# Evicting the feed-forward matmuls with one VectorE instruction, in a macaron block on eight cores

### What is the reference?

```python
def ffn(x, weight):                       # x: layernorm(x)
    alpha = max(mean(abs(weight)), eps)
    w_q = clip(round(weight / alpha), -1, 1)
    beta = max(max(abs(x), axis=-1, keepdims=True) / 127, eps)
    x_q = clip(round(x / beta), -127, 127)
    return (x_q @ w_q) * alpha * beta     # weight 2048 x 2048

x = x + 0.5 * ffn(layernorm(x), W)
x = x + attn(layernorm(x))                # five projections, conv, scan
x = x + 0.5 * ffn(layernorm(x), W)
```

### Which lines change?

In `mm`, an evicted group was scaled by ScalarE from PSUM into `t1a` or `t1b`, and added to `bigB` by GpSimd. Now one VectorE instruction reads PSUM, scales, adds and writes `bigB`. The stores of the last block of each phase are issued from SyncE's queue instead of GpSimd's.

```diff
-                        tbuf = t1_[os % 2]
-                        E.act(lambda e, p=p, ctx=ctx, tb=tb, tbuf=tbuf:
-                              e.activation(
-                                  out=tbuf.t[:], in_=p.t[:], func=AF.Identity,
-                                  scale=sc8b(ctx, 9, tb)),
-                              reads=[p, sb8], writes=[tbuf])
-                        E.pool(lambda e, xo=xo, tbuf=tbuf: e.tensor_tensor(
-                            bigB[:, xo], tbuf.t[:], bigB[:, xo], ALU.add),
-                            reads=[tbuf, bB], writes=[bB])
-                E.dma("pool", lambda e, tsl=tsl, hof=hof: e.dma_start(
+                        E.dve(lambda e, p=p, ctx=ctx, tb=tb, xo=xo:
+                              e.scalar_tensor_tensor(
+                                  bigB[:, xo], p.t[:], sc8b(ctx, 9, tb),
+                                  bigB[:, xo], ALU.mult, ALU.add),
+                              reads=[p, sb8, bB], writes=[bB])
+                E.dma("pool" if k < NTF - 1 else "sp",
+                      lambda e, tsl=tsl, hof=hof: e.dma_start(
...
-                    E.dma("pool", lambda e, tsl=tsl: e.dma_start(
-                        out=zn_out.t[tsl, :].rearrange(
...
+                    E.dma("pool" if k < NTF - 1 else "sp",
+                      lambda e, tsl=tsl: e.dma_start(
+                          out=zn_out.t[tsl, :].rearrange(
...
```

More of the change, by code:

```diff
@@ L586, in mm @@
                                    hof + tb * D + (os + 1) * 512)
-                        tbuf = t1_[os % 2]
-                        E.act(lambda e, p=p, ctx=ctx, tb=tb, tbuf=tbuf:
-                              e.activation(
-                                  out=tbuf.t[:], in_=p.t[:], func=AF.Identity,
-                                  scale=sc8b(ctx, 9, tb)),
-                              reads=[p, sb8], writes=[tbuf])
-                        E.pool(lambda e, xo=xo, tbuf=tbuf: e.tensor_tensor(
-                            bigB[:, xo], tbuf.t[:], bigB[:, xo], ALU.add),
-                            reads=[tbuf, bB], writes=[bB])
-                E.dma("pool", lambda e, tsl=tsl, hof=hof: e.dma_start(
[L597 to L600, removed]
+                        E.dve(lambda e, p=p, ctx=ctx, tb=tb, xo=xo:
[5 more added lines that the diff above has]
+                      lambda e, tsl=tsl, hof=hof: e.dma_start(
+                          out=dst_hbm.t[tsl, :].rearrange(
+                              "(b p) d -> p b d", p=128),
+                          in_=bigB[:, hof:hof + 2 * D].rearrange(
+                              "p (b d) -> p b d", d=D)),
+                      reads=[bB], writes=[dst_hbm])
                 if with_ln2:
@@ L650, in mm @@
                               reads=[bB, sb8], writes=[stg_p[tb]])
-                    E.dma("pool", lambda e, tsl=tsl: e.dma_start(
-                        out=zn_out.t[tsl, :].rearrange(
[L653 to L656, removed]
+                    E.dma("pool" if k < NTF - 1 else "sp",
+                      lambda e, tsl=tsl: e.dma_start(
+                          out=zn_out.t[tsl, :].rearrange(
+                              "(b p) d -> p b d", p=128),
+                          in_=stg[:, 0:2 * D].rearrange(
+                              "p (b d) -> p b d", d=D)),
+                      reads=[stg_p[0], stg_p[1]], writes=[zn_out])
             return pre_mm, tr, mm
```

### Where does the old version spend its time?

The page is one execution under the profiler, slowest core; times in us unless marked ns, Lnnn a source line. Parts: engine busy times, 40 slices in busy tenths (PEclk is TensorE's granted clock), DMA queues, the critical chain, the costliest instruction groups (busy, mean ns, idle before and its releaser), DMA issues.

```text
span 3497.2 us, 28697 instructions; the slowest of 8 cores (3467.4 to 3497.2 us)
## 1 busy us (share of the span) xinstructions
PE 2230.2 (64%) x9541; PEld 970.0 (28%) x9734; DVE 1136.4 (32%) x1329; ACT 850.2 (24%) x881; POOL 361.5 (10%) x276
## 2 busy tenths in 40 slices
PE   0004444444509997995799999992977794555446
PEld 0001111111204443442344444440322231222112
DVE  2665333333000002554134444442100016333342
ACT  0122333333302122332243434341000003222221
POOL 0001111111200000000000000000000001221113
PEclk9997777776759998998899999996988896877777
DMA  5531111111362313424444444435244342111111
GB/s 134 203 133 60 61 60 61 60 60 61 94 123 62 76 50 67 91 61 95 115 65 75 62 74 64 73 55 158 96 101 102 97 133 102 48 73 72 49 48 49
DMA packets 252623, 290.33 MB, mean 83 GB/s; under 512 B 168001, under 2 KB 208961, under 8 KB 240193
## 3 DMA queue, kind: packets, MB, share of 16 engines
q0 software_dynamic: 145632, 116.40, 18.0%
q1 hardware_dynamic: 80690, 130.15, 11.8%
q10 hardware_dynamic: 26160, 41.95, 3.6%
HBM read 239.19 MB, written 98.57 MB: 97 GB/s over the span
## 4 chain that ended last, share of the span: by engine, by line
PE 53%; DMA 16%; DVE 13%; ACT 9%; issue 7%; POOL 1%; DVEq 0%; SPq 0%; ACTq 0%; POOLq 0%
PE pmm L837 10%; PE pmm L846 10%; PE pmm L915 8%; PE pmm L723 8%; PE pmm L775 8%; PE pmm L571 7%; DMA wg<-Wo 3%; DMA bigA<-s_zn 3%; DMA s_zn<-stg 2%; DVE stt L452 2%; DVE stt L455 2%; PE pmm L921 2%; ACT stg L441 2%; DMA bigB<-s_x 2%; ACT stg L447 2%
## 5 line engine op out<-in xcount | busy, mean ns | idle before, releaser
L571 PE MATMUL pmm<-bigA,wg 128*128 128x512 bf16 x1998 | 529.4, 426 | 442.5 <-ACT t1a L589 409.3
L571 PEld LDWEIGHTS pmm<-bigA,wg 128*128 128x128 bf16 x2048 | 214.2, 107 | 734.7 <-issue 556.0
L837 PE MATMUL pmm<-bigA,wg 128*128 128x512 bf16 x1568 | 358.5, 380 | 63.7 <-DMA bigA<-s_u 62.0
L915 PE MATMUL pmm<-wg,bigA 128*128 128x512 bf16 x1252 | 293.8, 388 | 141.3 <-DMA wg<-Wo 139.4
L846 PE MATMUL pmm<-bigA,wg 128*128 128x512 bf16 x1568 | 356.7, 379 | 1.7
L723 PE MATMUL pmm<-bigA,wg 128*128 128x512 bf16 x1255 | 277.8, 381 | 119.7 <-DMA bigA<-s_zn 118.0
L546 PE MATMUL ptrb<-identb,wg 128*128 128x128 bf16 x512 | 109.1, 232 | 351.5 <-DVE wg L551 174.7
L795 DVE SCALAR_TENSOR_TENSOR sc<-sc,vecs 128x2048 f32<-128x2048 f32 x60 | 141.1, 2351 | 529.6 <-ACT sc L789 525.4
L775 PE MATMUL pmm<-bigA,wg 128*128 128x512 bf16 x1254 | 279.2, 380 | 22.3 <-DMA wg<-Wr 19.1
L441 ACT ACTIVATE stg<-bigB 128x2048 bf16<-128x2048 f32 x32 | 61.1, 1909 | 694.7 <-DMA bigB<-s_x 601.8
L837 PEld LDWEIGHTS pmm<-bigA,wg 128*128 128x128 bf16 x1600 | 156.8, 98 | 252.7 <-issue 65.4
(11 more groups left out here) (117 smaller groups left out, 1793.6 us busy)
## 6 DMA issues: line engine op xcount, KB each, us to landing
bigB<-WfT SPq DMA_DIRECT2D x32, 1024.0 KB, 5.1
bigB<-xN SPq DMA_DIRECT2D x8, 2048.0 KB, 11.1
s_x<-bigB POOLq DMA_DIRECT2D x8, 2048.0 KB, 7.3
bigB<-s_x SPq DMA_DIRECT2D x8, 2048.0 KB, 7.7
out<-bigB POOLq DMA_DIRECT2D x8, 2048.0 KB, 7.7
wg<-Wa POOLq DMA_DIRECT2D x20, 640.0 KB, 9.3
wg<-Wi POOLq DMA_DIRECT2D x20, 640.0 KB, 7.8
wg<-Wl POOLq DMA_DIRECT2D x5, 2048.0 KB, 16.8
```

The costliest lines, as they stand in the source:

```text
L571: e.matmul(p.t[:], wg[:, xof + i * TB + tb * 128: xof + i * TB + tb * 128 + 128], bigA[:, i * D + os * 512: i * D + (os + 1) * 512], start ...
L837: E.pe(lambda e, off=off, c=c, pr=pr, k=k: e.matmul(pr.t[:], wg[:, off:off + 128], bigA[:, c * T + k * TT: c * T + (k + 1) * TT], start=(c ...
L915: E.pe(lambda e, c=c, tb=tb, p=p: e.matmul(p.t[:], bigA[:, c * T + tb * 128: c * T + tb * 128 + 128], wg[:, c * 512:(c + 1) * 512], start= ...
```

### How fast was the old version?

| | us |
|---|---|
| time, median of 2 runs | 3497.77 (3494.36 to 3501.17) |
| profiled execution | 3499.07 |
| its span, core 0 | 3497.2 |
| TensorE matmul busy | 2230.2 (64%) |
| VectorE busy | 1136.4 (32%) |
| ScalarE busy | 850.2 (24%) |
| GpSimd busy | 361.5 (10%) |
| idle of TensorE before L571, put down to ScalarE's L589 | 409.3 |
| GpSimd's adds L593, both buffers | 122.0 + 118.1 |

### What did the forecast say?

The prediction took a per-block ring through load, quantizing, transposes, matmuls, eviction and store, not TensorE, as the limit: 5.2 us more on fourteen blocks, 3498 + 73 - 2, or 3570 us, with 3525 to 3605 us eight times in ten.

### What happened to the run time?

New time over old: 1.0095, so slower.

The kernel became slower by about 1%: 3533.84 us against 3502.62 us (medians of all executions), ratio 1.0095 with a 95% interval of 1.008 to 1.0111. The direction was forecast, the size was not: 33 us were lost by the ratio (31 by the medians) where 72 were forecast. The time lies inside the range of 3525 to 3605 us, near its lower end; "slower by over 2%", the likeliest outcome by the forecast (0.53), did not come.

A forecast was written before the change was run, and what follows sets the result against it.

The forecast's parts named there:

- slower by over 2%: Whole kernel: the likeliest of three outcomes, chance 0.53, against 0.43 for within 2% and 0.04 for faster by over 2%.
- the first four evictions queued behind the quantizing: Feed-forward blocks: evictions wait in VectorE's queue behind the next block's quantizing, so group five is no longer hidden behind it.
- The terms up to group six: Quantizing ends about 2.7 us sooner; then eviction 0.7, group five 6.2, transposes 3.1 us: group six 4.4 us later.
- The block's end: From group six to the store: last eviction behind the last transpose copies, store 1.8 us later, less 1 us for TensorE.
- a warmer TensorE: Group six of each block: a warmer TensorE may give back 1 us.
- the stretches outside the ring: Outside the repeated blocks: only the last block of each phase changes, ending 1 us sooner; 2 us off the sum.
- the ends of the phases: Last block of each of the two feed-forward phases ends 1 us sooner, 2 us in the sum.
- The move of the last stores to SyncE's queue: Last block's stores of each phase: the forecast has no term for this move and gave it no gain.

### Why the direction was right and the size wrong

A block of 256 rows has eight groups of 16 matmuls and four PSUM buffers, so TensorE stops after four groups until one is evicted. The ring of a block, from its store to the next block's store, is what repeats: seven times in each phase. Forecast were 5.2 us more on each ring (4.4 us up to group six, 0.8 us behind it), 73 us in all, less 2 us at the last blocks of the two phases. Measured on the mean of the cores were 50.6 us in the blocks, less 17.9 us in the stretches outside them.

**The main cause of the slowdown, the first four evictions queued behind the quantizing, was forecast and is shown.** Before, TensorE was let go 4.8 us after ScalarE's quantizing pass began; with the evictions on VectorE it was let go after 13.06 us, when both halves of the quantizing had ended. Moving these four instructions ahead of the next block's statistics and quantizing, and nothing else, took the kernel from a ratio of 1.0095 to one of 0.9867 to the kernel before (on another chip), and the ring of a block from 92.4 and 81.6 us in the two phases to 85.6 and 75.6 us. The Trainium skill says in "PSUM — Partial Sum Buffer", section "Engine vs sequencer instructions", that the queues of ScalarE, VectorE and GpSimd are strictly first in, first out; the trace agrees: the evictions, whose groups were done at least 35 us earlier, start at 3125.48 us of the span, right behind the last quantizing pass (from 3123.21 us, 2.35 us long).

**The terms up to group six were right.** The quantizing was to end 2.7 us sooner without the GpSimd adds: it did by 2.75 us (14.89 to 12.14 us). Group six was to start 4.4 us later: it started 4.25 us later (17.60 to 21.85 us after ScalarE's pass, mean of both phases).

**The block's end was sized too high.** The forecast added 1.8 us for the last eviction behind the last transpose copies and took off 1 us for a warmer TensorE, 0.8 us in all. From group six to the store it was 0.2 us (22.64 to 22.85 us). The serial part was right: against the first matmul of the next block, the store was issued 1.8 us later (0.69 us ahead of it before, 1.14 us behind it after). But TensorE's clock gave back more than 1 us. Group six took 5.7 us before, at a granted clock of 0.64, and 4.4 us after, at 0.85 (mean of all rings of all cores). Before, TensorE waited about 4 us for the quantizing between group five and group six; after, only the transposes lie between them. With the first four groups back on ScalarE and GpSimd and the last four on VectorE, that wait was back, the clock over group six was 0.67, and the stretch took 23.8 us.

**The rest of the ring was taken as fixed, and in the second phase it was not.** From the store to ScalarE's quantizing pass it took 1.16 us less there (38.01 to 36.85 us), 0.8 of it in the store itself (7.91 to 7.10 us from issue to the load behind it). On all eight cores the store took 6.9 to 7.0 us in every second block before and 7.7 to 9.8 us in the others; after, it took 6.9 to 7.3 us in 44 of 48. What lengthened some stores before isn't settled. Together these made the ring 4.2 and 3.4 us longer and not 5.2. The first block of each phase lost 2.2 and 2.8 us. Over fourteen blocks that is 50.6 us where 73 were forecast: 22 us too many, of which 9 lie in the ring from the quantizing pass to the store, 8 in the stretch from the store to the pass, and 5 in the first blocks.

**The largest single step that failed was the stretches outside the ring**, which the forecast put at 2 us for the ends of the phases and at nothing elsewhere, and which measured 17.9 us:

- The last block of the first phase took 4.5 us less (from the seventh block's store to the last layer-norm store), that of the second phase 5.0 us less (to the end of the kernel). In each, 1.9 us lie between the last matmul and the store (2.98 to 1.06 us): 1.4 us by one VectorE instruction of 0.75 us in place of a ScalarE pass, a GpSimd add and their hand-over, and 0.5 us by the issue from SyncE's queue. Another 1.8 us are the lateness of the seventh block's store, from which these stretches count: the ring pays for it, since a load waits for that store, and the last block has no load behind it. 0.8 us lie in the 128 matmuls of the last block (28.6 to 27.8 and 29.3 to 28.5 us). In the second phase that goes with the granted clock, 0.95 before and 0.98 after; in the first, TensorE also stopped for 0.4 us on six of eight cores before, for evictions that stood in ScalarE's queue behind the layer norm of the block before. The last store of the kernel, from its issue to the end, took 0.5 us less.
- The move of the last stores to SyncE's queue, which the forecast gave no gain, let the next weights be loaded 15 us before the layer-norm store and so ahead of the transposed loads: 6.1 us (98.7 to 92.6 us). With the move alone undone that stretch took 101.8 us; with the move alone made, the kernel before took 0.9979 (0.9959 to 1.0) of its time.
- 2.3 us lie between the phases, where nothing was changed. Their cause is open.

So the direction came from the mechanism that was forecast. That the time still fell inside the range owes to its width: both parts of the error went the same way.

The first phase's stop, before the change, core 0 (start us, us, engine, line, what [idle before <-releaser]):

```profile
906.74 4.08 ACT L646 ACTIVATE stg<-bigB,stt 128x2048 bf16<-128x2048 f32 x2 [0.63 <-DVE stt L638]
910.72 0.67 ACT L589 ACTIVATE t1a<-pmm,stt 128x512 f32<-128x512 f32 x1
911.53 13.97 PE L571 MATMUL pmm<-bigA,wg 128*128 128x512 bf16 x62 [0.38 <-ACT t1a L589]
```

Windows over the matmuls of one block, core 0 (stretch, us, busy us of PE, PEld, DVE, ACT and POOL, granted clock, DMA share, GB/s). Group six in the kernel before:

```profile
3118.10:3122.80 4.70, 4.66 (x17) 1.86 (x16) 0.20 (x1) 0.00 (x0) 0.00 (x0) 0.74 0.01 3
```

Groups five and six in the kernel after:

```profile
3126.40:3131.60 5.20, 5.12 (x18) 2.01 (x18) 2.18 (x3) 0.00 (x0) 0.00 (x0) 0.71 0.00 0
3134.50:3138.00 3.50, 3.47 (x17) 1.57 (x16) 0.93 (x3) 0.00 (x0) 0.00 (x0) 1.00 0.00 0
```

Group five ran at 0.71 on average (part of it at 1.2 GHz, part at 2.4 GHz), group six at 2.4 GHz throughout. So did 49 of the 96 group sixes in the kernel after, and none in the kernel before.

### What carries over to other kernels?

When an eviction moves to another engine, look up what stands ahead of it in that engine's queue at the moment at which the last free PSUM buffer fills; the price is the time until that work ends, less what the matmuls would have waited for that same work anyway, and not the time of the eviction. Here it went from a loss to a gain when the evictions were emitted ahead of that work. The same reading belongs to a store that moves to another queue: ask what stood behind it. A phase that repeats must be costed together with its first and last turns, where other things stand in the queues and the sign can be the other one: here each of the seven repeated blocks lost up to 4.2 us, and the last one gained 4.5 to 5.0 us.

### What did the runs show of the hardware that was not expected?

- VectorE and GpSimd did not share their access to SBUF in parts, they took turns by whole instructions. A GpSimd add of 128x512 takes 1.26 us alone, and 2.06 to 3.41 us beside the quantizing; a VectorE pass of 1.23 us takes 2.10 to 2.30 us, about 1 us more. Who starts first keeps its length: before, the last pass of the quantizing's first half (L530) began just ahead of an add and took 2.35 us, and the add 3.41 us; with the first add starting at the same time, the add took 1.25 us and L530 3.41 us. The Trainium skill says in "SBUF — State Buffer", section "SBUF: two separate sides", that the port pair that VectorE and GpSimd share is an exclusive lock: of a GpSimd instruction and a VectorE one (in a two-port mode, or with two SBUF inputs while the GpSimd one reads SBUF) the one that starts first holds it for its whole length, and the other waits. These rows agree; L530 has two SBUF inputs, and the adds read SBUF.
- VectorE's scaled add from PSUM (128x512 float32) took 746 ns, 55 ns more than its plain add from PSUM (691 ns), so that the fused eviction is shorter than ScalarE's 0.68 us and GpSimd's 1.26 us one after the other.
- TensorE's pause has a price of its own beyond its length: behind it 16 matmuls took 4.9 to 6.6 us in the kernel after, at a granted clock of 0.60 on the mean, against 3.5 us at the full clock. The forecast had this price for group five and only part of what group six got back.
